# A decoder layer on eight cores: new instruction orders on every engine, and weights stored as contiguous blocks

### What does this kernel compute?

```python
x = _layernorm(x + _L0_attn_ref(x, L0_attn_W_Q, L0_attn_W_K, L0_attn_W_V, L0_attn_W_out, L0_attn_b_out), axis=-1)
x = _layernorm(x + _L0_xattn_ref(x, ctx_1024, L0_xattn_ln_w, L0_xattn_ln_b, L0_xattn_Wq, L0_xattn_Wkv, L0_xattn_Wout, mask_BxS2xS_ik0, 5), axis=-1)
x = _layernorm(x + _L0_ffn_ref(x, L0_ffn_w_gate, L0_ffn_w_up, L0_ffn_w_down), axis=-1)
```

### What does the change do?

Two things. The weights lie in memory so that each piece that one transfer loads is a contiguous block; before, a piece was a range of columns of a wider array with one row for each partition. And the call lists of all four engines, with GEN_ITEMS, MASKED, EXPS, HIGHS and LOWS that describe them, are in a new order. The calls and the matmuls are the same in number; some examples of what changed place:

```diff
-            weights.append((arrays[w][:, at:at + size], parts, view, place))
+            taken_from[w] = at + P * parts[0].shape[1] * parts[0].shape[2]
+            rows = arrays[w][at:taken_from[w]].rearrange("(p n) -> p n", p=P)
+            weights.append((rows, parts, view, place))
...
# TensorE, the first batch
             tm1.fill("nQ0")
             tm1.fill("nK0")
+            t0.scores(0)
             t0.fill("aQ1")
-            t0.scores(0)
+            t0.fill("aK1")
             t0.fill("aQ2")
-            t1.fill("aXK")
-            t0.fill("aXK")
             t0.scores(1)
+            t0.fill("aV1")
+            t0.fill("aV0")
             t0.transposed("a", 0)
             t0.fill("aQ3")
-            t0.fill("aK1")
-            t0.fill("aV1")
-            t0.fill("aV0")
+            t0.scores(2)
             t0.transposed("a", 1)
-            t0.scores(2)
+            t1.fill("aXK")
...
# TensorE, the last batches
-                t3.warm(4, 10)
                 t3.warm(4, 16)
+                t4.fill("fFFN1", low)
+                t4.fill("fFFN0", low)
+                t4.fill("oXV")
+                t4.fill("fFFN2", low)
+                t4.fill("oT201")
                 t3.warm(4, 17)
-                t3.warm(4, 1)
...
                 t5.fill("fXOUT0")
                 t5.fill("fXOUT1")
-                t4.fill("fDOWN0", low)
                 t4.fill("fDOWN1", low)
+                t3.warm(4, 10)
                 t5.fill("fT30")
                 t5.fill("fT31")
+                t4.fill("fDOWN0", low)
...
+                t5.begin("fDOWN1", 2, low)
                 t5.begin("fDOWN0", 2, low)
-                t5.begin("fDOWN1", 2, low)
+                t5.more("fDOWN1", 4, low)
                 t5.more("fDOWN0", 4, low)
-                t5.more("fDOWN1", 4, low)
                 t5.more("fDOWN0", 5, low)
+                t5.fill("fDOWN0", low)
                 t5.more("fDOWN1", 5, low)
-                t5.fill("fDOWN0", low)
                 t5.fill("fDOWN1", low)
+                t3.warm(4, 1)
...
# VectorE, the end
             t5.moments_3(0)
             t5.fill("fDOWN1")
+            t5.y(0)
             t5.moments_3(1)
-            t5.y(0)
             t5.y(1)
```

More of the change, by code:

```diff
@@ L839, in _ @@
             tm1.fill("nK0")
+            t0.scores(0)
             t0.fill("aQ1")
-            t0.scores(0)
+            t0.fill("aK1")
             t0.fill("aQ2")
-            t1.fill("aXK")
-            t0.fill("aXK")
             t0.scores(1)
+            t0.fill("aV1")
+            t0.fill("aV0")
             t0.transposed("a", 0)
             t0.fill("aQ3")
-            t0.fill("aK1")
-            t0.fill("aV1")
-            t0.fill("aV0")
+            t0.scores(2)
             t0.transposed("a", 1)
-            t0.scores(2)
+            t1.fill("aXK")
             t0.values("a", 0)
+            t0.values("a", 1)
+            t0.fill("aXK")
             t0.transposed("a", 2)
-            t0.values("a", 1)
             t0.scores(3)
             t0.transposed("a", 3)
[L858 to L861, removed]
             t0.values("a", 2)
             t0.values("a", 3)
+            t0.fill("nQ0")
+            t0.fill("nK0")
+            t0.transposed("a", 4)
+            t1.fill("aQ1")
+            t0.transposed("a", 5)
             t1.scores(0)
-            t0.transposed("a", 5)
             t1.fill("aQ2")
-            t1.fill("aK1")
             t0.values("a", 4)
             t0.values("a", 5)
+            t1.scores(1)
             t1.transposed("o", 6)
-            t1.fill("oXV")
+            t1.fill("aK1")
+            t1.fill("aQ3")
             t1.transposed("o", 7)
-            t1.fill("aQ3")
-            t1.scores(1)
+            t1.fill("aV1")
             t1.values("o", 6)
             t1.values("o", 7)
+            t1.scores(2)
             t1.transposed("a", 0)
+            t1.fill("oOUT1")
             t1.fill("aV0")
-            t1.scores(2)
             t1.transposed("a", 1)
-            t1.fill("aV1")
-            t1.fill("oOUT1")
             t1.fill("oOUT0")
@@ L888, in _ @@
             t1.transposed("a", 3)
+            t1.fill("oXV")
+            t1.fill("nK0")
             t1.fill("nQ0")
-            t1.fill("nK0")
             t1.values("a", 2)
             t1.values("a", 3)
+            t1.transposed("a", 4)
             t1.fill("oT10")
             t1.fill("oT11")
-            t1.transposed("a", 4)
             t2.scores(0)
+            t1.transposed("a", 5)
             t2.fill("aQ1")
-            t1.transposed("a", 5)
+            t1.fill("oXQ0")
             t1.fill("oXQ1")
-            t1.fill("oXQ0")
             t1.values("a", 4)
@@ L905, in _ @@
             t2.scores(1)
+            t2.transposed("o", 7)
             t1.fill("oSIM10")
-            t2.transposed("o", 7)
+            t2.values("o", 6)
+            t2.values("o", 7)
+            t2.transposed("a", 0)
+            t2.fill("aK1")
+            t2.fill("aV1")
+            t2.fill("aV0")
             t2.fill("aQ3")
             t2.fill("aQ2")
[L910 to L915, removed]
+            t2.transposed("a", 1)
+            t1.fill("oT200")
+            t1.fill("oT201")
             t2.scores(2)
-            t1.fill("oT201")
-            t1.fill("oT200")
-            t2.transposed("a", 1)
+            t1.fill("oT210")
             t1.fill("oT211")
-            t1.fill("oT210")
             t2.values("a", 0)
+            t1.fill("oXPV0")
+            t1.fill("oXPV1")
             t2.values("a", 1)
-            t1.fill("oXPV1")
-            t1.fill("oXPV0")
             t2.scores(3)
@@ L928, in _ @@
             t2.fill("fXOUT")
+            t2.fill("oOUT0")
             t2.transposed("a", 3)
-            t2.fill("oOUT0")
             t2.fill("oOUT1")
+            t2.fill("nQ0")
             t2.fill("nK0")
-            t2.fill("nQ0")
             t3.fill("aQ1")
@@ L941, in _ @@
             t3.scores(0)
-            t2.transposed("a", 5)
             t1.fill("oEXACT")
             t3.fill("aK1")
-            t2.fill("fT3")
+            t2.fill("oXQ1")
+            t2.fill("oXQ0")
+            t2.transposed("a", 5)
             def from_ffn_on(low):
-                t2.fill("oXQ1")
-                t2.fill("fFFN0", low)
-                t2.fill("oXQ0")
+                t2.fill("oSIM00")
+                t3.transposed("o", 6)
+                t2.fill("fT3")
                 t2.values("a", 4)
                 t2.values("a", 5)
+                t2.fill("fFFN0", low)
+                t3.scores(1)
                 t2.fill("oSIM10")
-                t3.transposed("o", 6)
-                t2.fill("oSIM00")
-                t3.scores(1)
                 t3.transposed("o", 7)
                 t2.fill("fFFN1", low)
+                t3.values("o", 6)
+                t3.values("o", 7)
+                t2.fill("aXK")
+                t2.fill("fFFN2", low)
+                t3.transposed("a", 0)
+                t3.fill("aV0")
+                t3.fill("aV1")
                 t3.fill("aQ2")
-                t3.transposed("a", 0)
-                t2.fill("fFFN2", low)
+                t3.fill("aQ3")
                 t2.fill("fFFN3", low)
                 t3.scores(2)
-                t3.values("o", 6)
-                t3.values("o", 7)
-                t3.fill("aV0")
-                t3.fill("aQ3")
-                t3.fill("aV1")
                 t3.transposed("a", 1)
                 t2.fill("fFFN4", low)
-                t2.fill("aXK")
+                t2.fill("fFFN5", low)
                 t3.values("a", 0)
+                t3.transposed("a", 2)
                 t2.fill("oT200")
-                t2.fill("fFFN5", low)
-                t3.transposed("a", 2)
-                t2.fill("oT211")
+                t2.fill("oT201")
                 t3.scores(3)
@@ L979, in from_ffn_on @@
                 t3.values("a", 1)
+                t2.fill("oT211")
                 t2.fill("oT210")
-                t2.fill("oT201")
                 t2.fill("fDOWN0", low)
@@ L993, in from_ffn_on @@
                 t3.fill("fFFN0", low)
+                t3.fill("fFFN1", low)
+                t3.fill("oT10")
+                t3.fill("oT11")
+                t3.fill("fFFN2", low)
+                t3.fill("fFFN3", low)
                 t3.values("a", 2)
                 t3.values("a", 3)
-                t3.fill("oT11")
-                t3.fill("oT10")
-                t3.fill("fFFN1", low)
-                t3.fill("fFFN3", low)
-                t3.fill("fFFN2", low)
+                t3.fill("fFFN4", low)
+                t3.fill("oXQ0")
                 t3.fill("oXQ1")
-                t3.fill("oXQ0")
-                t3.fill("fFFN4", low)
                 t3.fill("fFFN5", low)
@@ L1028, in from_ffn_on @@
                 t4.fill("fXOUT")
+                t4.fill("oXQ1")
                 t4.fill("oXQ0")
-                t4.fill("oXQ1")
                 t4.fill("oSIM00")
@@ L1248, in _ @@
             split_high(1)
-            split_high(2)
-            split_high(3)
```

(414 more changed lines are left out.)

157 lines of the change are left out of this document (70 added, 87 removed), and 68 rows, old and new, of tables (EXPS, GEN_ITEMS, MASKED).

### What does the profiler show before the change?

One profiled execution on the slowest core, in us unless ns is written; L12 is line 12 of the kernel. 1 busy time (PEld: TensorE's weight loads), 2 busy tenths in 40 slices (PEclk: granted clock), 3 DMA queues, 4 the chain that ended last, 5 costly groups with the idle time before them and its releaser, 6 DMA issues.

```text
span 263.6 us, 6135 instructions; the slowest of 8 cores (260.6 to 263.6 us)
## 1 busy us (share of the span) xinstructions
PE 246.2 (93%) x2098; PEld 221.3 (84%) x2098; DVE 208.2 (79%) x733; ACT 183.0 (69%) x525; POOL 52.2 (20%) x81
## 2 busy tenths in 40 slices
PE   6699999999999999999999999899999998999690
PEld 6699788888889898899888898798998988989680
DVE  2348698767978999899998999778789948977763
ACT  2469999999999999847876698823786071383250
POOL 1000010108020100032002120213332121255262
PEclk9689999999999999999999999999999999999997
DMA  6974520500020600002000000001000010000101
GB/s 95 321 257 130 182 62 3 208 4 4 0 62 0 179 2 0 2 2 53 0 2 4 0 1 2 0 31 53 15 1 2 0 42 0 0 2 1 41 3 42
DMA packets 5648, 11.93 MB, mean 45 GB/s; under 512 B 752, under 2 KB 1904, under 8 KB 5616
## 3 DMA queue, kind: packets, MB, share of 16 engines
q1 hardware_dynamic: 5616, 11.51, 14.7%
HBM read 10.46 MB, written 1.05 MB: 44 GB/s over the span
## 4 chain that ended last, share of the span: by engine, by line
PE 75%; DVE 13%; issue 5%; ACT 4%; POOL 2%; POOLq 0%; DVEq 0%; ACTq 0%
PE gen L582 30%; PE s_ps L582 9%; PE s_ps L769 8%; PE z_ps L816 5%; PE pt_ps L793 3%; PE pt_ps L798 2%; PE pt_ps L794 2%; PE gen L710 2%; PE z_ps L818 2%; PE gen L668 2%; PE pt_ps L835 2%; DVE SM L1756 2%; PE gen L720 1%; DVE pmax L1640 1%; PE s_ps L724 1%
## 5 line engine op out<-in xcount | busy, mean ns | idle before, releaser
L1181 ACT ACTIVATE SM<-SM,least 128x128 f32<-128x128 f32 (+1 forms) x128 | 57.1, 458 | 6.1 <-DVE least L1756 6.1
L1756 DVE CUSTOM_DVE_ANT_0 SM<-s_ps,causal 128x128 f32<-128x128 f32 (+1 forms) x128 | 38.3, 352 | 6.2 <-issue 4.2
L1770 DVE TENSOR_SCALAR SM<-SM,total 128x256 f32<-128x256 f32 (+1 forms) x128 | 32.5, 318 | 1.1
L1086 ACT ACTIVATE PT<-pt_ps 128x512 f32<-128x512 f32 (+1 forms) x64 | 29.4, 493 | 4.9 <-PE pt_ps L794 3.9
L1181 ACT ACTIVATION_READ_ACCUMULATOR SM<-SM,least 128x1 f32 x128 | 26.0, 203 | 0.0
L769 PE MATMUL s_ps<-KT,QT 64*128 64x256 f32 (+1 forms) x256 | 25.3, 337 | 0.3 <-DVE least L1756 0.2
L2154 POOL TENSOR_TENSOR H_lo<-gated,H_hi 128x256 fp32r<-128x256 f32 x18 | 13.4, 751 | 50.1 <-ACT H_hi L1086 50.1
L769 PEld LDWEIGHTS s_ps<-KT,QT 64*128 64x128 f32 x256 | 18.3, 187 | 3.8 <-issue 2.4
L816 PE MATMUL z_ps<-PT,Vt 128*64 128x256 f32 x128 | 21.0, 398 | 0.0
L1086 ACT ACTIVATE Z_hi<-z_ps 128x512 fp32r<-128x512 f32 x16 | 9.6, 602 | 11.0 <-PE gen L582 7.7
L793 PE MATMUL pt_ps<-ident,SM 128*128 128x128 f32 x64 | 16.5, 285 | 0.0
(11 more groups left out here) (299 smaller groups left out, 826.0 us busy)
## 6 DMA issues: line engine op xcount, KB each, us to landing
xT_in<-in_xT SPq DMA_DIRECT2D x4, 256.0 KB, 4.2
x_in<-in_x SPq DMA_DIRECT2D x4, 256.0 KB, 3.4
out<-rows SPq DMA_DIRECT2D x3, 256.0 KB, 2.1
SX<-in_wq SPq DMA_DIRECT2D x1, 512.0 KB, 8.5
rows<-in_wv SPq DMA_DIRECT2D x1, 512.0 KB, 7.7
xwk<-in_xwkv SPq DMA_DIRECT2D x1, 512.0 KB, 10.2
QX<-in_xwkv SPq DMA_DIRECT2D x1, 512.0 KB, 7.4
QP<-in_xwq SPq DMA_DIRECT2D x1, 512.0 KB, 7.3
```

The lines of the kernel that those rows point to most:

```text
L1086: return act.activation(o, i, ACT.Copy)
L1181: ins = act.activation(part, part, ACT.Exp, scale=-1.0, bias=least[:, i % 4, n:n + 1], accum_out=total[:, i % 4, n:n + 1])
L1756: ins = dve.tensor_tensor_reduce(SM[:, i % 4, at:at + keys], s_ps[bank][:, col:col + keys], causal[:, S - keys:S], -SCALE, -3 * NEG, ALU.a ...
L1770: ins = dve.tensor_scalar(part, part, total[:, i % 4, n:n + 1], None, ALU.mult)
```

### What were the times without the change?

| what | before |
|---|---|
| time, median of 3 | 266.73 us (264.83 to 284.62) |
| profiled execution: time, span | 265.38 us, 263.6 us |
| TensorE busy | 246.2 us, 93% |
| VectorE busy | 208.2 us, 79% |
| ScalarE busy | 183.0 us, 69% |
| GpSimd busy | 52.2 us, 20% |
| chain that ended last, by engine | TensorE 75%, VectorE 13%, issue 5%, ScalarE 4% |
| HBM read | 10.46 MB |

### What did the forecast say?

TensorE was taken to bound the kernel; 1.3 (start) + 0.5 (softmax) + 1 (190 to 250 us) + about 0.5 between = 3.3 us, from 266.73 to about 263.2 us, range 259.5 to 266.8 us.

### Did it help?

New time over old: 0.9877, so faster.

The changed kernel takes 263.01 us (median of 6, 262.69 to 263.13) against 265.84 us before. The ratio is 0.9877, with a 95% interval of 0.9854 to 0.9899: faster by 1.2%, within the 2% band. The quotient of the two medians is 0.989, inside that interval. The forecast was 263.2 us.

A forecast was written before the change was run, and what follows sets the result against it.

The forecast's parts named there:

- the start was put at 1.3 us: Before the first projection: sooner landing of the first weight piece takes 1.3 us off the idle time of TensorE.
- the order was put at 2 us: After the start: earlier softmax 0.5 us, filled idle time at 190 to 250 us 1 us, about 0.5 us between.
- about 0.5 between: Last term of the sum: about 0.5 us more gain, placed only as "between".
- the first piece lands 1 to 1.5 us sooner: First weight load: contiguous pieces land 1 to 1.5 us sooner, which comes off the 3.31 us idle time one for one.
- a contiguous piece reads memory in one run: Weight loads: same bytes and same rows per partition, but memory read in one run, hence the landing 1 to 1.5 us sooner.
- the slow stretch behind the wait probably stays: Six microseconds from 8.95 us: TensorE at about half speed loses some 2.8 us, and this probably stays.
- TensorE is full from 25 to 190 us: Middle of the kernel: TensorE busy 163.31 of 165 us, so a new order can win at most 1.7 us there.
- 0.5 us through an earlier softmax: Softmax chain: scores before the first aQ1 and aXK moved back start it earlier, which buys some 0.5 us.
- The strongest way to a slower time: Middle of the kernel: new order leaves TensorE idle, six stalls of 1 us give 270 us; slower by over 2%: chance 0.06.
- the moved product and the moved warm-up fill 1 us: 190 to 250 us: fDOWN0 of the third batch behind fT31 and moved warm-up matmuls fill perhaps 1 of 4.1 us idle.
- the tail keeps its length: After 250 us: the chain down product, statistics, deviation, store stays the same for the last half.
- an earlier down product pays for the new place of y(0): After 250 us: y(0) ahead of moments_3(1) costs at most what the earlier fDOWN0 gives, some 0.4 us.

### Why the time was predicted right, and which steps were wrong

The main cause of the 1.2% is the pitch of the weight rows in memory (the distance from one partition's row to the next), through the load of the first weights. With the layout alone changed the kernel took 263.23 us, ratio 0.9879, against 0.9877 for the whole change; with the order alone it took 267.02 us, ratio 1.0009. The forecast of 263.2 us, range 259.5 to 266.8 us, held the measured 263.01 us, but that it came so close is in part luck. Two mis-sized terms cancelled: the start was put at 1.3 us and gave all of it, the order was put at 2 us and gave none. The forecast also started from 266.73 us, where six executions of the kernel before have a median of 265.84 us. Its terms make 3.3 us, which from 266.73 us gives 263.4 us and not 263.2 us; the term "about 0.5 between" among them had no row, and no run shows it.

- **That the first piece lands 1 to 1.5 us sooner.** The direction was right, the size too small. On the slowest core the split of the first piece starts at 4.48 us instead of 8.22 us, 3.7 us sooner, and the 3.31 us that TensorE idled there are gone. Over all cores it starts at 4.22 to 5.30 us instead of 5.74 to 8.37 us. Since the time is that of the slowest core, it is the late end of this spread that counts, and one core's profile page doesn't show the spread.
- **That it does so because a contiguous piece reads memory in one run.** This was wrong. With the pieces left scattered and only the rows of wq and wk moved 2 KB further apart, to a pitch of 10 and 6 KB, the kernel had a ratio of 0.9876, and the first piece landed in 3.7 us instead of 6.9 us. It was the pitch of 8 and 4 KB. That rows at such a pitch fall on the same part of the memory is an inference. The Trainium skill, "DMA: Bandwidth & Descriptors", section "Latency and other measured facts", has the same remedy, padding the pitch by a few KiB or laying tiles out contiguously, for row pitches at large powers of two. Its slow figures are for 2 MiB and more (164 GB/s, against 207 GB/s at 512 KiB); here 8 KB is already slow, and the measurement decides.
- **That the slow stretch behind the wait probably stays.** It went. Before, four of eight cores ran at a granted clock of 0.50 to 0.63 from 9 to 13 us, on the lower of the two levels (1.2 and 2.4 GHz) for most of it, after TensorE had idled 1.5 to 3.5 us; afterwards no core did. Twelve more warm-up matmuls in the kernel before, which kept TensorE busy until the weights came, brought a ratio of 0.9934 with weights as late as ever, and no core at a lowered clock in the first 25 us. The Trainium skill, "TensorE: Matmul & The Clock Gate", section "What's actually happening", says that the throttled clock is the default and that activity releases it; the longer warm-up agrees with that. That run also delays the cores whose weights come early, so it doesn't show how the layout's 1.2% divides into clock and landing.
- **That TensorE is full from 25 to 190 us, so the order buys little there, 0.5 us through an earlier softmax.** That TensorE is the limit was right, the 0.5 us weren't. With the layout in both, the new order starts the first softmax step at 11.69 to 12.24 us instead of 12.88 to 14.19 us. But TensorE then waits 1.2 us for Z_lo, a low half that VectorE writes, and 0.8 us for a softmax step between 25 and 66 us, on all eight cores, and on the slowest the stretch's idle time is 1.96 us instead of 0.42 us before the change. The strongest way to a slower time, new idle time in the middle, came about in this size.
- **That the moved product and the moved warm-up fill 1 us between 190 and 250 us.** On the slowest core the idle time there went from 4.10 to 3.60 us, half of that. The product moved into the late wait for NT_lo (another low half from VectorE) fills it: 2.03 us with the new layout and the old order; with the new order about 0.75 us are left, for x_in. But three of the four late warm-up calls and a product that had covered an earlier wait, for NT_lo of the batch before, have moved away from it, and with the new order all eight cores wait 1.54 to 1.75 us there, at about 225 us. A core that keeps its clock comes out 1.1 us later with the new order than with the old one (260.3 against 259.2 us, both with the new layout): its idle time grows by some 1.7 us from 25 to 66 us and 0.8 us from 215 to 236 us, and falls by 1.3 us from 236 to 250 us. What the fill does win is clock. With the old order, three of eight cores fell to 0.79 of full clock between 242 and 250 us behind the wait of 2.03 us, and the slowest took 261.3 us; with the new one none did. The two effects leave the slowest core at 261.2 us. With the new layout, the old order and only two warm-up calls moved into that wait the kernel took 261.80 us, ratio 0.9798, less than the 263.01 us with the new order as a whole.
- **That the tail keeps its length.** From the end of the pair of matmuls through which the last chain runs to the end of the span it is 7.25 us before (256.35 to 263.6 us) and 7.26 us after (253.94 to 261.2 us), as forecast in sum. The reason given, that an earlier down product pays for the new place of y(0), the scaling step of the first half, isn't shown: the last scaling step starts 3.78 us behind that pair instead of 3.50 us, and what follows its start takes 3.48 us instead of 3.75 us.

### What carries over to other kernels?

On eight cores, look at the first wait for a load on every core and not on the slowest alone: the spread over cores is what the slowest core pays, and a row pitch of 4 or 8 KB can make it. A wait of TensorE costs twice if the clock falls behind it, so a waiting time of some 2 us that can't be filled with work is worth a few idle matmuls at just that place. Before moving such a filler, ask what it covers where it stands: here a filled wait of 2.03 us was paid for with a new one of 1.5 us. When a change has two halves, run each alone before crediting the one that took the work: here one moved the time and hundreds of moved calls did not.

### What was not expected of the hardware?

- A pitch of 8 KB against 10 KB, with the same 2 KB rows, the same 256 KB and scattered either way, makes the first weight transfer take 6.9 us instead of 3.7 us from issue to landing on the slowest cores.
- The same idle time doesn't lead to the same clock. All eight cores waited 2.03 us for NT_lo with the new layout and the old order; three fell to half clock, the slowest of them about 1.3 us after the wait, and five didn't. Of eight cores with 2.02 to 2.16 us there, one fell in the kernel before, two with the longer warm-up at the start, two with only the pieces of wq and wk contiguous, and six with the rows of wq and wk 2 KB further apart. At the start of the kernel before, one core idled 1.50 us and fell, while another idled 1.30 us and didn't; with the order alone, cores that idled 1.59 and 1.74 us at the start didn't fall, and those with 1.92 and 2.40 us did. Between 215 and 250 us no core fell behind the waits of 1.54 to 1.75 us for NT_lo in the changed kernel, nor with the new layout, the old order and two warm-up calls moved, where the wait for NT_lo is 1.14 to 1.27 us.
